# A three-stage pipeline over sixteen sequences: groups of 2, 3, 3, 4 and 4 in place of four groups of 4

**Trace summary.** The page is one execution under the profiler, slowest core; times in us unless marked ns, Lnnn a source line. Parts: engine busy times, 40 slices in busy tenths (PEclk is TensorE's granted clock), DMA queues, the critical chain, the costliest instruction groups (busy, mean ns, idle before and its releaser), DMA issues. The chain is left out here.

```text
span 566.4 us, 4346 instructions; the slowest of 8 cores (558.8 to 566.4 us)
## 1 busy us (share of the span) xinstructions
PE 355.8 (63%) x1222; PEld 174.3 (31%) x1222; DVE 445.0 (79%) x487; ACT 137.0 (24%) x230; POOL 218.6 (39%) x183
## 2 busy tenths in 40 slices
PE   2489984793445569546473953645526756769496
PEld 1134431330211123212031421213423424456375
DVE  2786349999999999999999899972999969791110
ACT  0233540321033024103300610113204200513322
POOL 0013214696336359633533764430343333340000
PEclk9879987797686879968585978768666987879799
DMA  8110153243252332323326534587277797988741
GB/s 208 51 69 1 37 145 90 76 124 91 72 163 72 74 90 75 110 79 97 91 73 161 132 109 148 166 63 106 73 143 185 62 275 51 301 128 89 165 150 60
DMA packets 39851, 63.09 MB, mean 111 GB/s; under 512 B 4000, under 2 KB 37776, under 8 KB 39824
## 3 DMA queue, kind: packets, MB, share of 16 engines
q1 hardware_dynamic: 26464, 42.08, 37.2%
q10 hardware_dynamic: 13360, 20.70, 11.4%
HBM read 56.23 MB, written 4.10 MB: 107 GB/s over the span
## 5 line engine op out<-in xcount | busy, mean ns | idle before, releaser
L1033 POOL TENSOR_TENSOR rs<-r_s,state 128x500 f32<-128x500 f32 x128 | 164.3, 1289 | 195.6 <-DVE state L835 193.7
L825 DVE TENSOR_TENSOR kv<-vrep,k_s 128x500 f32<-128x500 f32 x128 | 162.5, 1269 | 29.0 <-DMA vrep<-v_rows 22.8
L835 DVE TENSOR_TENSOR_SCAN state<-w_s,kv 128x500 f32<-128x500 f32 x128 | 153.0, 1195 | 4.7
L581 PE MATMUL front<-m_buf,x_f 128*128 128x104 f32 x256 | 45.8, 310 | 24.8 <-ACT x_f L1119 16.8
L683 PE MATMUL y_ps<-rs,value_sum 128*32 128x500 f32 x256 | 41.2, 721 | 32.1 <-DVE y L845 22.9
L581 PEld LDWEIGHTS front<-m_buf,x_f 128*128 128x128 f32 x256 | 44.2, 224 | 46.7 <-ACT x_f L1119 20.3
L1058 POOL TENSOR_TENSOR x_f<-x_f,xn 128x500 f32<-128x500 f32 x32 | 39.9, 1267 | 45.0 <-DVE x_f L934 45.0
L592 PE MATMUL front<-ahead_buf,x_f 128*104 128x256 f32 x128 | 43.8, 431 | 4.5 <-ACT m_buf L1113 4.1
L508 PE MATMUL tail<-y,w_o 128*128 128x500 f32 x32 | 21.6, 813 | 30.9 <-DVE h_res L919 27.0
L1119 ACT ACTIVATE x_f<-front,b 128x104 f32<-128x104 f32 x64 | 21.7, 346 | 74.9 <-PE front L581 74.7
L516 PE MATMUL front<-m_buf,tm_w 128*128 128x500 f32 x80 | 38.4, 607 | 0.0
(11 more groups left out here) (113 smaller groups left out, 441.5 us busy)
## 6 DMA issues: line engine op xcount, KB each, us to landing
vrep<-v_rows SPq DMA_DIRECT2D x128, 250.0 KB, 3.4
x_f<-in_W ACTq DMA_DIRECT2D x6, 1024.0 KB, 11.7
ahead_buf<-in_W ACTq DMA_DIRECT2D x6, 1024.0 KB, 10.3
ahead_buf<-in_x ACTq DMA_DIRECT2D x3, 1000.0 KB, 8.1
ahead_buf<-in_W SPq DMA_DIRECT2D x2, 1024.0 KB, 11.9
x_f<-in_W SPq DMA_DIRECT2D x2, 1024.0 KB, 5.7
v_rows<-v_f ACTq DMA_DIRECT2D x8, 250.0 KB, 4.0
out<-h_res ACTq DMA_DIRECT2D x3, 500.0 KB, 7.9
```

The source lines that it names most:

```text
L581: last = nc.tensor.matmul(h_banks[q % H_BANKS][:, 0:PLACES], w1[:, e % 2, i, n * P:(n + 1) * P], x_got[:, e % 2, i * PLACES:(i + 1) * PLACES],
L825: nc.vector.tensor_tensor(kv[:, 0:cols(g)], vrep[:, u % VREP_RING, 0:cols(g)], k_s[:, g % 2, c, 0:cols(g)], ALU.mult).then_inc(kv_ready, 1)
L835: nc.vector.tensor_tensor_scan(state[:, u % RING, 1:cols(g) + 1], w, kv[:, 0:cols(g)], 0.0, ALU.mult, ALU.add).then_inc(scanned, 1)
L1033: nc.gpsimd.tensor_tensor(rs[:, (g * UNITS + u) % RS_RING, 0:cols(g)], r, state[:, u % RING, 0:cols(g)], ALU.mult) \
```

**Timings so far.**

| What | Before |
|---|---|
| Time, median of 3 runs (lowest to highest) | 569.39 us (568.71 to 569.74) |
| The profiled execution's own time | 568.23 us |
| Its span, slowest core | 566.4 us |
| VectorE busy | 445.0 us (79%), 487 instructions |
| GpSimd busy | 218.6 us (39%), 183 instructions |
| TensorE busy | 355.8 us (63%), 1222 matmuls |
| First and last scan unit begin | 83.1 us, 505.2 us |

**Reference program.**

```python
h = pool_pairs(x, tok_w)                    # (128, 125, 256)
a = layernorm(h)
# RWKV6: five mixed inputs, then r, k, v, g and a decay w for each token
r, k, v, g, w = projections(a, previous_token(a))
def step(state, rkvw):                      # over the tokens of one sequence
    a = k_t[..., :, None] * v_t[..., None, :]
    y = einsum('bhk,bhkv->bhv', r_t, state + u[None, :, :, None] * a)
    return w_t[..., :, None] * state + a, y
h = h + (headnorm(y) * g) @ Wo
h = h + experts(layernorm(h))               # 8 experts, 256 -> 1024 -> 256
```

**Patch.** The tuple of group sizes changes, and everything that derives from it: the number of groups is 5 instead of 4 and the number of walks 9 instead of 8. The buffers stay sized for the largest group, 4. The operations of a group get 250, 375, 375, 500 and 500 elements. The 298 tokens that a core gives to the experts, all in group 0 before, now lie in groups 0 and 1.

```diff
-SIZES = (4, 4, 4, 4)
+SIZES = (2, 3, 3, 4, 4)
 NG = len(SIZES)
 assert sum(SIZES) == BL
 STARTS = tuple(sum(SIZES[:g]) * T for g in range(NG))
```

**Effect.** New time over old: 1.0105, so slower.

The changed kernel takes 575.2 us (median of 4 runs, 572.91 to 578.48) against 569.57 us, a ratio of 1.0105 (95% interval 1.0054 to 1.0156): about 1% slower. The profiled execution took 572.91 us with a span of 570.8 us, 4.4 us more than the 566.4 us before. (Medians here are over all runs of a kernel; the ratios leave out the runs in which one die was slowed.)

What follows compares the result with a forecast made beforehand. The prediction took VectorE to bound the kernel from first scan to last, with a half-idle start: -26 us at the start, +20 for added units and other operations, +12 of moved work, +6 in sum, so 575 us, range 567 to 582.

Steps and rivals of the forecast that it cites:

- VectorE paces the scans: From first scan to last VectorE sets the pace: busy 96.4 of 99.5 us in the first group's scan stretch.
- The units: In the scans, a fifth group adds 32 units of kv and scan near 0.45 us each, costing 14 to 19 us.
- The scan's part that doesn't depend on the length: In each VectorE scan, about 136 ns is fixed whatever the number of elements.
- The other operations of a further walk: In the added scan walk, VectorE's operations besides kv and scan cost 3 us.
- the work that moves out of the start: Projections of 2 sequences and pooling of 3 leave the half-idle start for the full stretch: some 12 us.
- The last two scans and the experts: At the kernel's end, the last two scans and the experts behind them keep their sizes.
- The gain at the start: Ahead of the first scan, shorter pooling, norm and projections let it begin near 57 us instead of 83: 26 us gained.
- The strongest way to the other side: Start shrinks to 45 us, units' fixed part partly hides behind GpSimd: kernel about 561 us; chance of faster 0.25.

**Why the prediction was right, and where two of its terms were off.**

The main cause of the slowdown: a fifth group adds 32 scan units (in each VectorE does a multiplication, kv, and a scan) to the part of the kernel where VectorE has no free time. Eight sequences that took 203.6 us of scan walks take 230.8; kv and scan account for 14.2 us of this, gaps between instructions for 3.4, and other work of VectorE, most of it moved out of the time ahead of the first scan, for 9.7. The earlier first scan gives back only 20.0, and the walk behind these three, whose tail is one of 3 sequences, 3.75. Two runs show that the price comes with the further units and not with the short first group. With groups of 4, 2, 2, 4 and 4 the same eight sequences took 228.7 us and the kernel 583.4 us; and with the old four groups and nothing changed but the first group's units done in halves, each half in the order of a real unit, the kernel took 581.0 us against 569.2.

Point by point:

- That VectorE paces the scans, so that added instructions count in full and the start is worth only its own length: right. In the three walks that scan the groups of 2, 3 and 3 VectorE was busy 221.9 of 230.8 us.
- The units, forecast at 14 to 19 us: right, 14.2 + 3.4 = 17.6 us, 0.55 us a unit. The reasoning within was partly wrong. I added kv's start-up and, where kv meets GpSimd's multiplication, GpSimd's. In fact, where they meet, kv's start-up hides in the wait (0.89 us is the 0.63 of GpSimd's operation and 0.26 for 250 elements) and only GpSimd's counts: two of 250 take 1.26 us and one of 500 took 1.07. Where they don't meet, kv's own counts. The scan's part that doesn't depend on the length, put at 136 ns, was 154.
- The other operations of a further walk, forecast at 3 us, and the work that moves out of the start, forecast at 12: too high. The trace doesn't tell the two apart; together they are the 9.7 us by which VectorE's other work in these walks rose, 7.8 of projections, pooling and norm and 1.9 of tail operations.
- The last two scans and the experts, forecast as unchanged: nearly so. The walk ahead of the last scan got 3.75 us shorter; VectorE's wait for the loads that kv reads fell from 14.7 to 12.6 us there and its busy time by 1.6 us, the tail in it being one of 3 sequences instead of 4. The rest took 0.9 us more.
- The gain at the start is the mis-sized term: 26 us forecast, 20.0 measured. "The first scan begins near 57 us" failed; it began at 63.1. From the first use of the mixing weights to the first kv there were 38.0 us before and 26.9 after, 71%, although the group has half the elements and the next one, whose pooling runs beside it, three quarters. TensorE fills most of that time (34.70 of 38.00 us before, 22.03 of 26.90 after), and part of it ran at a lower clock. Here are its eight matmuls with the mixing weights, before and after, and eight later ones of the size after:

```profile
43.90 3.62 PE L516 MATMUL front<-m_buf,tm_w 128*128 128x500 f32 x8
34.97 3.70 PE L516 MATMUL front<-m_buf,tm_w 128*128 128x250 f32 x8
52.40 1.85 PE L508 MATMUL front<-x_f,w_r 128*128 128x250 f32 x8
```

  And the stretches in which the first two lie, before and after (length; busy time and count on PE, PEld, DVE, ACT, POOL; granted clock; DMA share; GB/s):

```profile
43.90:48.05 4.15, 3.62 (x12) 1.44 (x9) 3.31 (x10) 0.00 (x0) 0.00 (x0) 1.00 0.00 0
34.60:38.46 3.86, 3.86 (x12) 2.88 (x13) 2.31 (x10) 0.00 (x0) 0.00 (x0) 0.50 0.00 0
```

  With half the elements they took as long, at a granted clock of 0.50 (the 1.2 GHz level) instead of 1.00 (2.4 GHz), after TensorE had stood idle for 3.45 us waiting for VectorE, which was building the experts' token lists; before, that idle time was 0.46 us. The later eight took 1.85 us, in a stretch granted 1.00, so the lower clock cost about as much again, an estimate of 1.85 us on this core, the slowest; on the others the clock at this time lay between 0.50 and 0.80. The last piece, from the end of the projections to the first kv, hardly shrank either (76.66 to 83.06 before, 57.32 to 63.06 after). Five table loads of ScalarE, 1.28 us each whatever the group's size, also lie in the 26.9 us; what keeps the rest of it long was not tested.

That the forecast of 575 us met the measured 575.2 so closely is luck. The sum, -26 + 20 + 12 = +6, came near the measured 5.6 us (4.4 between the spans) because the start's 6 us too much were balanced by 2.3 too much of moved work, 2.4 of extra units and other operations, and the 3 us given back late. The direction and the mechanism, a full VectorE that pays for every added unit, were not luck. The strongest way to the other side needed a first scan at 45 us; it came 18 us later than that.

The Trainium skill bears on the start-ups and on the waiting. The Trainium skill, "VectorE: DVE Perf Modes", section on the TRN2 errata, gives an fp32 add of two tensors of N elements a time of (N + 151) / 0.96 ns, so by estimate 418 ns for 250 elements and 678 for 500. The trace agrees for kv where it meets nobody: 0.42 and 0.68 us. The Trainium skill, "SBUF — State Buffer", section "SBUF: two separate sides", says that a VectorE operation with two SBUF inputs and a GpSimd operation that reads SBUF take a shared pair of ports exclusively, and the one that starts first holds it for its whole instruction. The trace agrees: kv, with two SBUF inputs, waits out GpSimd's 0.63 us, while the scan, which reads one input from PSUM, takes 0.67 to 0.68 us with GpSimd at work or not.

**What to carry to other kernels.**

Smaller leading groups shorten the fill of a pipeline, but where the pacing engine is full they pay a start-up for each unit of each further group: price the units (here 32 x 0.55 us) and the other work that the full part gains (9.7 us) against what the start really gives back (20.0 us here, of which only 10.3 was idle time of VectorE). What was paid was nearly the same in the two kernels with five groups, 27.2 and 25.1 us; what came back depended on the first sizes, 20.0 us with groups of 2, 3 and 3 in front and 8.6 with 4, 2 and 2. And when an experiment splits operations, look whether the split also changes which engine comes first, or it measures something else.

**What the runs showed of the hardware that I had not expected.**

- Some 0.07 us decide who waits. With kv 0.03 us after the scan it went ahead of GpSimd and took 0.43 us; with a second wait, on something long done, it came 0.10 us after, found GpSimd 0.03 us ahead, and took 0.89 us. That one wait on half of one group's kv moved the kernel from 1.0035 to 1.0201 of the time before, and the walk from 102.1 to 112.0 us.
- When kv went first, GpSimd's multiplication took 0.86 us instead of 0.63, but ran on under the scan and, in the rows seen, delayed nobody.
- The start-up of a waiting VectorE operation passes during the wait: kv of 250 elements takes 0.42 us alone, yet beside GpSimd's 0.63 and 1.07 us it took 0.89 and 1.33, 0.26 more each time, and ended 0.28 to 0.29 us after GpSimd.
